# Batch-ordered token rows, projections inside the attention loop, and outputs divided between two block transposes

## What was changed

Tiles 0 to 7 hold the 64 image tokens of two batches each, and tiles 8 to 17 the text tokens in batch order; `segments` says which batches a tile holds. The value tiles get 17 columns per head, 16 values and a column of ones, and the products read 32 columns from each head's start; the two products of a head become one, and even and odd heads go to columns of their own in PSUM. VectorE transposes that result in 32x32 blocks into SBUF, inverts the denominators, which then lie one per query, multiplies, and transposes back. Once a tile's batches are done, its projection, residual addition and statistics are taken inside the loop, one tile per iteration from b = 3 on, 13 in all; five follow after the loop. The order of some loads ahead of the loop changes too, and an output tile is stored by one DMA for each batch in it.

```diff
+    def segments(i):
+        if i < NI:
+            return [(2 * i + x, 0, IMG, IMG * x) for x in range(2)]
+        found, at = [], P * (i - NI)
+        end = min(at + P, B * TXT)
+        while at < end:
+            n = min(TXT - at % TXT, end - at)
+            found.append((at // TXT, IMG + at % TXT, n, at - P * (i - NI)))
+            at += n
+        return found
+    def last_batch(i):
+        return segments(i)[-1][0]
+    READY = sorted(range(NT), key=lambda i: (last_batch(i), i))
-        PW = 3 * HD
-        VW = H // 2 * PW
-        LATE = 4
+        PW = HD + 1
+        VW = H * PW
+        OW = 2 * HD
+        LATE = 5
+        def value_cols(b, hd):
+            flat, o = (weights, VW * b) if b < B - LATE else (Vm_flat, VW * (b - (B - LATE)))
+            return flat[:, o + PW * hd:o + PW * hd + OW]
+        QB = (T + 31) // 32
+        attended = sb("attended", [P, 2 * 2 * QB * OW])
+        by_query = attended[:, :].rearrange("p (r q b w) -> p r q b w", r=2, q=2, w=OW)
+        shares = xn_flat[:, 0:2 * QB * OW].rearrange("p (r b w) -> p r b w", r=2, w=OW)
+        taken = []
+        for b in range(B):
+            n = len(taken) - taken.count(None)
+            taken.append(n if n < NT and b - 2 >= last_batch(READY[n]) else None)
+        EARLY = len(taken) - taken.count(None)
...
             load_side(0, 1)
             load_side(1, 0)
             load_side(1, 1)
-            load_mrow(0)
+            load_side(2, 0)
+            load_side(2, 1)
...
             load_values(0)
             load_values(1)
-            load_side(2, 0)
-            load_side(2, 1)
+            load_mrow(0)
...
-                sp.dma_start(dram_tile(out, i), ot[0:tile_rows(i), i % NO, :]).then_inc(s_out[i % NO], 16)
+                for b, t, n, o in segments(i):
+                    sp.dma_start(out[b, t:t + n, :], ot[o:o + n, i % NO, :]).then_inc(s_out[i % NO], 16)
...
-                for q in range(2):
-                    last = nc.scalar.copy(dst[:, :, 2 * HD * q:2 * HD * q + HD],
-                                          bank(6 + n % 2, D)[0:m, :].rearrange("p (h w) -> p h w", w=2 * HD)[:, :, HD * q:HD * (q + 1)])
-                last.then_inc(a_v, 1)
+                nc.scalar.copy(dst[:, :, 0:HD], bank(6 + n % 2, D)[0:m, :].rearrange("p (h w) -> p h w", w=HD)).then_inc(a_v, 1)
...
-            def invert_sums(b):
+            def take_outputs(b):
                 dve.wait_ge(p_pv, b + 1)
-                V.reciprocal(rd, both[:, :, T:2 * T]).then_inc(d_rc, 1)
+                V.transpose(attended[:, :].rearrange("p (r n) -> p r n", r=2), both[:, :, 0:2 * QB * 32]).then_inc(d_tk, 1)
 
             def normalise(b):
-                dve.wait_ge(d_rc, b + 1)
-                V.tensor_tensor(tile_order(aT, b, 0), both[:, :, 0:T - LAST].rearrange("p r (a c) -> p r a c", c=8),
-                                rd[:, :, 0:T - LAST].rearrange("p r (a c) -> p r a c", c=8), ALU.mult)
-                V.tensor_tensor(tile_order(aT, b, 1), both[:, :, T - LAST:T], rd[:, :, T - LAST:T], ALU.mult).then_inc(d_at, 1)
+                dve.wait_ge(d_tk, b + 1)
+                link(V.reciprocal(rd, by_query[:, :, :, :, HD]))
+                for r in range(2):
+                    last = V.tensor_tensor(shares[:, r].rearrange("p b (q d) -> p q b d", q=2), by_query[:, r, :, :, 0:HD],
+                                           rd[:, r].unsqueeze(3).to_broadcast([P, 2, QB, HD]), ALU.mult)
+                link(last)
+                V.transpose(aT[:, :, IMG * b:IMG * (b + 1)], shares[:, :, 0:2])
+                o = B * IMG + TXT * b
+                V.transpose(aT[:, :, o:o + 32 * (QB - 2)], shares[:, :, 2:QB]).then_inc(d_at, 1)
...
+            def add_residual(n):
+                i, m = READY[n], tile_rows(READY[n])
+                dve.wait_ge(p_pj, n + 1)
+                V.tensor_tensor(h[0:m, i, :], bank(5 if n < EARLY else (0, 1, 6, 7)[n % 4], D)[0:m, :], h[0:m, i, :], ALU.add).then_inc(d_r, 1)
+            def residual_stats(n):
+                dve.wait_ge(d_r, n + 1)
+                V.bn_stats(st[:, READY[n], 0, :], h[:, READY[n], :]).then_inc(d_pr, 1)
...
                 if b:
-                    invert_sums(b - 1)
+                    take_outputs(b - 1)
+                if taken[b] is not None:
+                    add_residual(taken[b])
                 if b + 2 < B:
                     maxima(b + 2, 1)
                 if b:
                     normalise(b - 1)
+                if taken[b] is not None:
+                    residual_stats(taken[b])
...
-                def product(r, c, n, values, weights):
+                for r in range(2):
                     for j in range(HQ):
                         hd = HALF * r + 2 * j + q
-                        last = mm(accumulated(r, j)[:, c:c + n], values(hd), weights[:, hd, 0:n],
-                                  start=(q == 0 and c == 0), stop=(q == 1 and c == T + P), tile_position=(0, 32 * j))
-                    return last
-
+                        mm(accumulated(r, q, j), value_cols(b, hd), pe_all[:, hd, :], start=(q == 0), stop=False, tile_position=(0, 32 * j))
                 for r in range(2):
-                    product(r, 0, T, lambda hd: values_of(b)[:, hd // 2, HD * q:HD * (q + 2)], pe_all)
-                    product(r, T, T, lambda hd: dsel[:, q, :], pe_all)
-                for r in range(2):
-                    product(r, P, TL, lambda hd: Vl[:, z, hd // 2, HD * q:HD * (q + 2)], pk)
-                    last = product(r, T + P, TL, lambda hd: dsel[:, q, :], pk)
+                    for j in range(HQ):
+                        hd = HALF * r + 2 * j + q
+                        last = mm(accumulated(r, q, j)[:, P:T], Vl[:, z, PW * hd:PW * hd + OW], pk[:, hd, :], start=False,
+                                  stop=(q == 1), tile_position=(0, 32 * j))
                 last.then_inc(p_pv if q else p_pv0, 1)
...
+            def project(n):
+                i = READY[n]
+                m = tile_rows(i)
+                if n < EARLY:
+                    pe.wait_ge(d_at, last_batch(i) + 1)
+                if n >= EARLY + 4:
+                    pe.wait_ge(d_r, n - 3)
+                o = bank(5 if n < EARLY else (0, 1, 6, 7)[n % 4], D)
+                for k in range(KD):
+                    last = mm(o[0:m, :], aT[:, k, P * i:P * i + m], wp[:, k, :], start=(k == 0), stop=(k == KD - 1))
+                last.then_inc(p_pj, 1)
...
                 if b:
                     weigh(b - 1, 1)
+                if taken[b] is not None:
+                    project(taken[b])
                 shifted(b, 0)
                 if b + 2 < B:
                     scores(b + 2, 1)
+                if taken[b] is not None:
+                    pe.wait_ge(d_r, taken[b] + 1)
                 shifted(b, 2)
                 shifted(b, 1)
```

More of the change, by code:

```diff
@@ L62, in tile_rows, with flat_tile, tile_flat, parts_of @@
         return P if i < NT - 1 else B * LAST
[L64 to L71, removed]
+    def segments(i):
[8 more added lines that the diff above has]
+        return found
+    def flat_tile(v, i, part):
+        b, t, n, o = segments(i)[part]
+        if i < NI:
+            return v.rearrange("p k (b t) -> p k b t", t=T)[:, :, b:b + 2, 0:IMG]
+        return v[:, :, T * b + t:T * b + t + n]
+    def tile_flat(v, i, part):
+        b, t, n, o = segments(i)[part]
+        v = v.rearrange("p (k t) -> p k t", k=KD)
+        return v.rearrange("p k (b t) -> p k b t", t=IMG) if i < NI else v[:, :, o:o + n]
+    def parts_of(i):
+        return 1 if i < NI else len(segments(i))
     def flat_rows(m):
         return min(P, N - P * m)
[L76 to L85, removed]
+    def last_batch(i):
+        return segments(i)[-1][0]
+    READY = sorted(range(NT), key=lambda i: (last_batch(i), i))
     qk_dram = nc.dram_tensor("qk_scratch", (2, 2, HD, H, N), fp16, kind="Internal").ap()
@@ L178, in early_fusion_block @@
         xn = sb("xn", [P, 2, D])
-        PW = 3 * HD
-        VW = H // 2 * PW
-        LATE = 4
+        PW = HD + 1
+        VW = H * PW
+        OW = 2 * HD
+        LATE = 5
         RB = (B + 1) // 2
-        EXPERTS = (2, 3, 4, 5, 6, 0, 1, 7)
+        EXPERTS = (2, 3, 4, 5, 6, 1, 0, 7)
         Qs = arena[:, 0:SQ].bitcast(fp16)
@@ L201, in early_fusion_block, with by_head @@
         w16 = arena[:, SQ + SK:SQ + SK + 6 * D].bitcast(fp16).rearrange("p (s w k d) -> p s w k d", s=2, w=3, k=KD)
+        NV = 2
         xnR = arena[:, SQ + SK + 6 * D:SQ + SK + 6 * D + KD * B * TL].bitcast(fp16).rearrange("p (a n) -> p a n", a=2 * KD)
-        NV = 2
-        Vm_flat = sb("Vm", [P, LATE * VW])
+        Vm_flat = sb("Vm", [P, LATE * VW + HD])
         Vr_flat = sb("Vr", [P, 2 * VW])
-        Vl = sb("Vl", [P, NV, H // 2, PW])
-        v_groups = [t.rearrange("p (b h w) -> p b h w", h=H // 2, w=PW) for t in (weights[:, 0:(B - LATE) * VW], Vm_flat[:, :], Vr_flat[:, :])]
+        Vl = sb("Vl", [P, NV, VW + HD])
+        def by_head(t):
```

(133 more changed lines are left out.)

2 lines of the change are left out of this document (removed).

## The program it belongs to

```python
h = tokens_of_patches(x)                   # (16, 64, 256): layernorm, product with W, layernorm
h = concatenate([h, txt], axis=1)          # 16 batches of 64 + 77 = 141 tokens, 256 wide
# attention, 16 heads of 16, causal, on z = layernorm(h)
q, k, v = (split_heads(z @ w + b) for w, b in ((wq, bq), (wk, bk), (wv, bv)))
att = softmax(where(causal, einsum('bhqd,bhkd->bhqk', q, k) / 4, -inf))
y = einsum('bhqk,bhkd->bhqd', att, v).transpose(0, 2, 1, 3).reshape(b, t, 256)
h = h + y @ wp + bp
# mixture of experts: 8 experts of width 512, the best two of each token
h = h + (sum_of_two(gate * expert(layernorm(h))) @ Wf + bf)
```

## The kernel as it stood

| | |
|---|---|
| median of 3 runs | 576.78 us (572.45 to 579.81) |
| the profiled execution | 572.77 us, span 570.9 us |
| TensorE busy | 486.7 us (85%) |
| VectorE busy | 367.1 us (64%) |
| ScalarE busy | 284.0 us (50%) |
| GpSimd busy | 269.7 us (47%) |
| mean granted TensorE clock | 0.925 |
| chain that ended last | PE 61%, DVE 20%, DMA 8%, issue 5%, ACT 4% |

### Profiler output for the unedited kernel

One profiled execution on the slowest core, in us unless ns is written; L12 is line 12 of the kernel. 1 busy time (PEld: TensorE's weight loads), 2 busy tenths in 40 slices (PEclk: granted clock), 3 DMA queues, 4 the chain that ended last, 5 costly groups with the idle time before them and its releaser, 6 DMA issues.

```text
span 570.9 us, 16164 instructions
## 1 busy us (share of the span) xinstructions
PE 486.7 (85%) x6242; PEld 328.3 (57%) x6242; DVE 367.1 (64%) x795; ACT 284.0 (50%) x530; POOL 269.7 (47%) x303
## 2 busy tenths in 40 slices
PE   8974699578988888868951899999999999999877
PEld 8863356236656666657851356666666666665455
DVE  2879572067678786838778576666666666666145
ACT  4556455215655664651340065555666666665153
POOL 9300260007467566650060388888766666563100
PEclk9998599899799998989855799999999999999979
DMA  8900145746467673230040265555555555553484
GB/s 235 252 1 1 50 158 180 140 75 165 110 154 170 158 163 95 68 96 1 1 147 19 79 200 205 200 201 199 199 198 198 198 194 195 185 195 121 128 262 116
DMA packets 44356, 81.53 MB, mean 143 GB/s; under 512 B 6128, under 2 KB 30592, under 8 KB 44288
## 3 DMA queue, kind: packets, MB, share of 16 engines
q0 software_dynamic: 14288, 52.31, 28.7%
q1 hardware_dynamic: 28880, 25.52, 17.5%
q10 hardware_dynamic: 1120, 2.71, 1.6%
HBM read 65.13 MB, written 14.93 MB: 140 GB/s over the span
## 4 chain that ended last, share of the span: by engine, by line
PE 61%; DVE 20%; DMA 8%; issue 5%; ACT 4%; POOL 1%; SPq 0%; POOLq 0%; ACTq 0%; DVEq 0%
PE ps L1561 19%; PE ps L1581 10%; PE ps L1447 7%; PE ps L1337 4%; DVE attended L1040 3%; PE ps L1571 3%; DVE mx L1013 3%; PE ps L1491 3%; DMA qk_scratch<-weights 2%; PE ps L1625 2%; PE ps L1553 2%; PE ps L1351 2%; DMA arena<-y_scratch 1%; PE ps L1370 1%; DMA stage<-in_L_ffn_W 1%
## 5 line engine op out<-in xcount | busy, mean ns | idle before, releaser
L1561 PE MATMUL ps<-weights,shared_c 128*128 x516 | 125.3, 379 | 0.8 <-ACT shared_c L806 0.8
L755 ACT ACTIVATE arena<-ps,shift 128x512 f32<-128x512 f32 x64 | 40.3, 679 | 67.3 <-PE ps L1351 67.2
L1561 PEld LDWEIGHTS ps<-weights,shared_c 128*128 128x128 f16 x516 | 47.0, 98 | 41.7 <-issue 1.1
L811 ACT COPY arena<-ps 128x1024 f16<-128x1024 f16 x43 | 43.5, 1012 | 50.8 <-PE ps L1571 50.8
L1581 PE MATMUL ps<-weights,arena 128*128 x516 | 64.8, 274 | 2.4 <-ACT arena L811 2.4
L1013 DVE TENSOR_REDUCE mx<-ps 128x8 f32<-128x1024 f32 x32 | 38.5, 1203 | 39.3 <-PE ps L1351 39.1
L606 POOL DMA_INDIRECT y_scratch<-shared_c,dst_i x43 | 43.0, 1001 | 40.3 <-DVE shared_c L1190 35.2
L1581 PEld LDWEIGHTS ps<-weights,arena 128*128 128x128 f16 x516 | 45.9, 97 | 26.0 <-issue 19.3
L579 POOL DMA_INDIRECT shared_c<-x_scratch,src_i x43 | 40.9, 951 | 37.0 <-DVE tab L1173 24.5
L572 POOL TENSOR_TENSOR weights<-stage,weights 128x512 f16<-128x512 f32 x24 | 27.9, 1161 | 59.9 <-ACT weights L748 59.7
L591 POOL DMA_INDIRECT arena<-in_b,tab x43 | 47.6, 1107 | 13.1 <-issue 13.1
(11 more groups left out here) (226 smaller groups left out, 1029.2 us busy)
## 6 DMA issues: line engine op xcount, KB each, us to landing
stage<-in_L_ffn_W POOLq DMA_DIRECT2D x24, 256.0 KB, 3.8
weights<-in_L_ffn_W POOLq DMA_DIRECT2D x24, 256.0 KB, 4.3
arena<-qk_scratch SPq DMA_DIRECT2D x32, 141.0 KB, 4.1
weights<-in_patches SPq DMA_DIRECT2D x8, 384.0 KB, 11.2
x_scratch<-shared_c SPq DMA_DIRECT2D x3, 768.0 KB, 3.7
qk_scratch<-weights ACTq DMA_DIRECT2D x4, 564.0 KB
qk_scratch<-weights SPq DMA_DIRECT2D x4, 564.0 KB
arena<-qk_scratch SPq DMA_DIRECT2D x32, 70.5 KB, 4.3
```

What stands on the lines that cost most here:

```text
L755: nc.scalar.activation(pe_all[:, HALF * r + q:HALF * (r + 1):2, 0:P], bank(2 + r).rearrange("p (j k) -> p j k", j=HQ), ACT.Exp, bias=shift ...
L811: nc.scalar.copy(sT[:, t.z, :, :, :].rearrange("p s m n -> p (s m n)"), bank(2).bitcast(fp16)).then_inc(a_sT, 1)
L1561: last = mm(o, xt[:, z, x, k, :], wres[:, s, bass.ds(e, 1), c:c + HID].rearrange("p e n -> p (e n)"), start=(k + x + s == 0), stop=(k == K ...
```

## A guess before measuring

VectorE, carrying 0.5 us more per batch, was taken to become the loop's limit. Sum: 576.8 - 3 (loop) - 7.5 (projections behind it) - 1 (value-tile copies) + 0.5 (output stores) = 566 us, range 554 to 579 us.

## Timing with the edit

New time over old: 1.0346, so slower.

The changed kernel takes 596.8 us (median of 10 runs, 591.08 to 600.18) where the kernel before takes 576.29 us: 3.5% slower, ratio 1.0346 with a 95% interval of 1.0298 to 1.0394. The profiled execution took 594.22 us with a span of 592.5 us.

The account below looks back on a forecast made before the run.

Parts of the forecast that it names:

- A period of 7.7 us for a batch of the loop: Attention loop: the period falls from about 8 us to 7.7 us, some 3 us off the loop.
- TensorE freed by halving the weighted sum, 0.7 us twice a batch: Attention loop: dropping the ones-products takes about 0.7 us off each 1.45 us half of the weighted sum.
- VectorE's new load, 0.5 us more per batch: Attention loop: VectorE loses 2.5 us a batch, gains about 0.8, 1.6 and, in 13 of 16 batches, 0.8 us.
- The fear that the transposes run at half the assumed rate: Attention loop: 32x32 transposes at half rate add about 1.5 us to VectorE per batch, 22 us in all.
- the slower outcome that the forecast named: Whole kernel: about 588 us if the loop's transposes run at half rate; slower by over 2% given 0.12.
- Projections out of the tail, 7.5 us net: Behind the loop: five of 14 projections stay, about 9.5 us less; aggregating statistics first gives 2 us back.
- More output stores, 0.5 us: Output stores: more of them cost about 0.5 us.
- the forecast took 1 us off: Ahead of the loop: the single copy per value tile gives 1 us.

## Afterwards

### Why the prediction was wrong

The forecast was 566 us, with 554 to 579 us as its range; the measured time is 596.8 us.

**The main cause.** The new order of work in the loop turned a harmless operation into a cost. A product of 16 elements a partition on VectorE, which reads two operands from SBUF, came to meet GpSimd's subtraction of the expert weights in nearly every batch. It waits until the subtraction ends: 1,156 ns on average instead of 175, some 16 us in 16 batches (16 x 0.98), against 2.9 us in the kernel before. TensorE idles behind it, and its clock is granted at 0.5 in part of the loop; there the work that stands between two maxima, the projection included, takes about twice as long. The two are tied, and together they are the loss: with zeros written in place of the subtraction, so that GpSimd reads no SBUF, the changed kernel took 567.9 us, 1.2% faster than the kernel before instead of 3.5% slower, the product took 175 ns in all 16 batches and the loop's clock rose from 0.78 to 0.89. The same edit to the kernel before changed nothing (ratio 1.0008), so the price belongs to the change.

**How much is clock.** With products of no use added, which kept the clock at 1.00 throughout the loop but left the waits, the changed kernel took 580.6 us. Zeros and added products together took 577.8 us, as the added products then lengthened each batch by about their 1.25 us. The two shares therefore do not add up to a whole that these runs can split. That each is real is shown. That the waits pull the clock down is shown by the clock's rise when they go; that they are not its only cause is shown by the 0.89 that is left, and by the 0.82 with the projections moved out as well.

**A period of 7.7 us for a batch of the loop: the step that failed.** The kernel as changed takes about 10.6 us, and the loop grew by 25.0 us where it was to shrink by 3. The sum took the period before, about 8 us, and changed it only by the operations removed and added. It put at nothing any new wait of the operations that stay, and it priced the projection at 0.9 us; the small product took 1.5 to 1.7 us in half of the batches and the projection 2.0 us at half clock. The trace before showed that the product can wait: it took 1,278 ns once and 494 to 828 ns in four more batches. What was missed is that in a loop of steady period the product and the subtraction can meet at the same place each time. With zeros in place of the subtraction the loop was 2.3 us shorter than before (119.99 against 122.25 us) and six of its last eleven batches took 7.7 us. That this is the forecast number is in part luck: by the forecast's own terms VectorE gained 0.5 us a batch and TensorE lost 0.5 us, and 7.7 us does not follow from them.

**TensorE freed by halving the weighted sum, 0.7 us twice a batch: right as work, wrong as time.** The products with ones are gone, and where the clock is full a batch without a projection takes 6.4 us. But the forecast took all matmul durations at full clock. In the changed kernel the remaining half of the sum often takes 0.89 + 0.28 us at half clock, where the doubled one took 1.3 to 1.45 us at full clock: most of the gain is given back.

**VectorE's new load, 0.5 us more per batch: right as work.** The transpose of 640 elements was put at 0.8 us and took 0.84; the short reciprocal, two products and two transposes were put at 1.6 us and took about 1.6 (0.27 + 2 x 0.34 + 0.31 + 0.34); the residual addition and statistics, put at 0.8 us, took 0.81. The fear that the transposes run at half the assumed rate was unfounded, and the slower outcome that the forecast named came by another way.

**Projections out of the tail, 7.5 us net: right in direction, half in size.** From the last output to the end of the last router product the kernel after takes 34.4 us against 38.5 us. Five projections took 6.05 us instead of 4.6, and each tile of the router's transposes and logits 1.17 us where most took 0.6 to 0.7, because the clock there is 0.63 on average where it was 0.91. This half clock does not come from the wait for GpSimd: with zeros in place of the subtraction the same stretch took 35.1 us. Nor are the projections in the loop the whole loss: with all of them behind the loop the kernel gained some 10 us and was still 1.7% slower than before (0.7 to 2.6%), and without the waits it made no difference where they stood (567.3 and 567.9 us).

**More output stores, 0.5 us: too small.** From the last product of the experts to the end the kernel before takes 38.8 us and, with zeros written on GpSimd, 38.9 us; the changed kernel and its five variants take 40.2 to 42.3 us. The chain that ended last runs there through SyncE's issues of the stores, about 0.3 us each. That the stores are the reason was not tried alone. Ahead of the loop, where the forecast took 1 us off, the first output came 1.4 us earlier.

**The wait itself.** Of the Trainium skill the page "SBUF — State Buffer", section "Who interferes with whom", says that a VectorE instruction with two SBUF inputs contends with a GpSimd instruction that reads SBUF, and not with one that only writes it. The run with zeros agrees: GpSimd wrote the same 512 columns, the product ran beside that write in 11 batches and waited in none of 16. The same page of the Trainium skill also has it, in the section "SBUF: two separate sides", that whichever starts first holds the port. By the recorded starts this trace differs: the product began at 183.46 us, GpSimd's subtraction at 183.95 us, and it was the product that waited.

**What stays open.** Which part of the change brings the product and the subtraction together is not known. It is not the projections alone: with all of them behind the loop the wait was as long, on the next small operation but one. The product also became another instruction with the same operands, in lines that the diff leaves out. That form is not needed for the wait, as the old form waited too (1,278 ns, until 0.04 us behind a subtraction), and the operation that waited with the projections moved out has the same form in both kernels; what the new form alone does to the time was not tried. Nor was a version tried that keeps the subtraction and shifts it in time.

### What to carry to other kernels

When a change shortens a loop that several engines run in step, list the small operations of VectorE that read two SBUF operands and ask what GpSimd does at that point of the period; a meeting of the two in each iteration costs the whole wait each time if the operation stands on the chain, and more if TensorE's clock falls behind it. Then ask what TensorE's busy share will be: work taken off TensorE can lower its clock (with the projections moved out of the loop it fell from 0.78 to 0.53, and without the waits from 0.89 to 0.82), so a forecast needs a second sum with the chain's matmuls at half clock. A cheap way to test for the first is to let GpSimd write without reading, in the kernel before as well as in the changed one.

### What the runs showed of the hardware

- A VectorE operation of 175 ns with two SBUF inputs stayed recorded as running until 0.04 us behind the end of GpSimd's 1.17 us subtraction. It took 1.52 to 1.70 us in eight batches, so it was already held 0.3 to 0.5 us ahead of the subtraction's recorded start.
- The recorded starts of the two instructions do not show which one waits. In the changed kernel's nine batches with waits of 1.3 us and more the operation began 0.26 to 0.27 us after the start of a DMA issue on GpSimd that a subtraction followed. In the one batch in which it began 0.16 us after such a start (195.00 against 194.84 us) it took 175 ns, and the next operation, begun at 195.21 us, was held in its place for 1.43 us instead of 0.19.
- With the subtraction replaced by a write alone, the early part of the wait went too, though GpSimd went on issuing its DMAs: in the kernel before with that edit the operation took 175 ns when it began 0.27 us after the start of a DMA issue (195.81 against 195.54 us).
- TensorE's granted clock fell from 1.00 to 0.50 between 185 and 186 us, after the stretch from 182 us in which it had been busy for about a third of the time, and stayed there through the 5 us of unbroken work that followed. With the projections moved out of the loop it stayed at 0.52 for 100 us at a busy share of 87% (87.1 us of 100), since at half clock the same work fills more of the time.
- A 32x32 block transpose of fp32 on VectorE took 840 ns for 640 PSUM elements per partition, and 312 and 336 ns for 128 and 192 elements out of SBUF.
